# Layer-conditioned residual kernel on one core: moving the transposes of the input tiles from TensorE to 32x32 block loads and VectorE

**Trace summary.** How to read it: one execution, slowest core, us unless ns; L and a number is a source line. 1 busy time by engine, 2 the same in 40 slices (tenths; PEclk the granted TensorE clock), 3 DMA queues, 4 the chain that set the end, 5 groups by cost and what they waited for, 6 DMA issues and landing times.

```text
span 81.6 us, 1252 instructions
## 1 busy us (share of the span) xinstructions
PE 74.9 (92%) x388; PEld 47.2 (58%) x388; DVE 60.0 (74%) x104; ACT 53.9 (66%) x131; POOL 58.9 (72%) x41
## 2 busy tenths in 40 slices
PE   5977999999889999999999999999999999999820
PEld 5634848766776644843664366647538455587700
DVE  1000117869799969899979969998999989988830
ACT  0372256295978279992956999479979496098740
POOL 3006314069989999999999999999799999991000
PEclk9999999999999999999999999999999999999995
DMA  0889899994000000000000000715160430701895
GB/s 19 245 235 298 255 276 365 352 346 135 8 0 0 0 0 4 0 0 8 4 0 0 0 0 0 257 65 192 48 209 0 158 112 0 257 1 48 274 306 144
DMA packets 10734, 9.42 MB, mean 115 GB/s; under 512 B 1060, under 2 KB 10728, under 8 KB 10728
## 3 DMA queue, kind: packets, MB, share of 16 engines
q1 hardware_dynamic: 10352, 9.24, 35.9%
q10 hardware_dynamic: 376, 0.10, 0.5%
HBM read 5.15 MB, written 4.19 MB: 115 GB/s over the span
## 4 chain that ended last, share of the span: by engine, by line
PE 86%; DMA 4%; ACT 3%; DVE 2%; issue 1%; SPq 1%
PE ps_y L743 25%; PE ps_down L711 10%; PE ps_io L686 10%; PE ps_io L697 8%; PE ps_up L731 6%; PE ps_down L718 5%; PE ps_up L732 5%; DMA x_nat<-in_x_dram 4%; PE ps_sum L733 2%; PE ps_y L754 2%; PE ps_up L754 2%; PE ps_sum L743 2%; PE ps_down L743 2%; PE ps_io L673 1%; PE ps_y L787 1%; ACT hT L242 1%
## 5 line engine op out<-in xcount | busy, mean ns | idle before, releaser
L261 ACT ACTIVATE ps_y<-ps_y,vec_cols,demod 128x64 f32<-128x64 f32 x64 | 19.5, 401 | 4.9 <-PE ps_y L743 4.9
L743 PE MATMUL ps_y<-xm,wT 128*128 128x512 f32 x48 | 21.7, 592 | 0.0
L580 POOL TENSOR_TENSOR x_pair<-hT 128x512 f32<-128x512 f32 x8 | 10.2, 1276 | 10.9 <-ACT hT L242 5.7
L595 POOL TENSOR_TENSOR hT<-hT,off_sc 128x1024 f32<-128x1024 f32 x7 | 16.6, 2366 | 0.2
L743 PEld LDWEIGHTS ps_y<-xm,wT 128*128 128x128 f32 x48 | 9.0, 189 | 8.7 <-issue 8.1
L601 POOL TENSOR_TENSOR xm<-hT,style 128x1024 f32<-128x1024 f32 x7 | 13.3, 1905 | 0.3
L586 POOL TENSOR_TENSOR off_sc<-act_sum,up_tab 128x1024 f32<-128x1024 f32 x6 | 11.4, 1905 | 0.6 <-ACT act_sum L255 0.5
L392 DVE TENSOR_TENSOR ps_up<-ps_up,up_tab 128x1024 f32<-128x1024 f32 x8 | 9.8, 1228 | 1.7 <-PE ps_sum L733 1.5
L242 ACT ACTIVATE hT<-ps_io 128x1024 f32<-128x1024 f32 x7 | 7.2, 1030 | 4.1 <-PE ps_io L686 4.1
L405 DVE TENSOR_TENSOR hT<-ps_up,hT 128x1024 f32<-128x1024 f32 x8 | 9.8, 1221 | 0.2
L270 ACT ACTIVATE out_nat<-ps_io,shift 128x1024 f32<-128x1024 f32 (+1 forms) x9 | 8.2, 934 | 2.2 <-PE ps_io L697 1.9
(11 more groups left out here) (105 smaller groups left out, 112.4 us busy)
## 6 DMA issues: line engine op xcount, KB each, us to landing
x_nat<-in_x_dram SPq DMA_DIRECT2D x7, 512.0 KB, 8.3
out_dram<-out_nat SPq DMA_DIRECT2D x5, 512.0 KB, 2.9
out_dram<-out_nat SPq DMA_DIRECT2D x4, 256.0 KB, 2.3
x_nat<-in_x_dram SPq DMA_DIRECT2D x4, 128.0 KB, 2.6
out_dram<-out_nat SPq DMA_DIRECT2D x4, 128.0 KB, 2.4
w_sb<-in_L_cond_weight_dram SPq DMA_DIRECT2D x1, 256.0 KB, 4.9
up_sb<-n_L_cond_up_project_dram SPq DMA_DIRECT2D x2, 64.0 KB, 4.5
aff_sb<-in_L_cond_affine_w_dram SPq DMA_DIRECT2D x1, 128.0 KB, 4.5
```

What stands on the lines that cost most here:

```text
L261: last = act.activation(tokens, tokens, ACT.Relu, bias=vec_cols[:, DC + c:DC + c + 1], scale=demod[:, c, t * TB + b:t * TB + b + 1])
L580: pool.tensor_tensor(x_pair[:, t % 2], hT[:, t, 0], hT[:, t, 1], ALU.add).then_inc(x_paired, 1)
L595: pool.tensor_tensor(hT[:, t], hT[:, t], off_sc[:, t % 2], ALU.add).then_inc(x2_ready, 1)
L743: last = pe.matmul(y_bank(t, o), wT[:, c, o * P:(o + 1) * P], xm[:, t % 3, c], start=(c == 0), stop=(c == DC - 1))
```

**Timings so far.**

| what | value |
|---|---|
| median of 3 runs | 82.2 us (82.1 to 83.29) |
| span of the profiled execution | 81.6 us |
| granted TensorE clock, mean over the span | 0.989 |
| share of the chain that ended last: TensorE, DMA, ScalarE, VectorE | 86%, 4%, 3%, 2% |

**Task.**

```python
# x: (64, 64, 256) f32; cond: (64, 128) f32. Per batch b:
dg, db = cond @ down_gamma, cond @ down_beta          # (64, 64)
ug, ub = cond @ up_gamma, cond @ up_beta              # (64, 256)
down = einsum('bsd,bdh->bsh', x, down_project * dg[:, None] + db[:, None])
up   = einsum('bsh,bhd->bsd', relu(down), up_project * ug[:, None] + ub[:, None])
x2   = x + (up + x)
styles = cond @ (affine_w / sqrt(128)).T + affine_b   # (64, 256)
dcoefs = rsqrt(sum((weight * styles[:, None]) ** 2, axis=2) + 1e-8)
y    = einsum('blc,oc->blo', x2 * styles[:, None], weight) * dcoefs[:, None]
out  = x2 + clip(y + bias, -256, 256)
```

**Patch.** Tiles 1 to 7 of x are loaded as 32x32 blocks: four transfers a tile, each into 32 partitions, in runs of 32 floats (128 bytes). One VectorE instruction a tile transposes each block within SBUF straight into hT, so that TensorE's input transposes, their PSUM space and ScalarE's copies fall away for these tiles. Tile 0 is transposed by TensorE as before. For tiles 0 to 5 the sum over the channels is taken by a product of ones with both chunks of hT, without GpSimd's addition of the chunks; tiles 6 and 7 keep the addition. The freed PSUM bank gives the down projection three places instead of one, and the output transposes now run in two halves of a tile through one bank. Of y's two channel chunks ScalarE scales and clips the first; of the second VectorE scales and ScalarE clips, in tiles 0 to 6 alike. VectorE's scaling of the offset of tile 4 goes to GpSimd. z has a place for each tile, and the orders on all engines are rewritten around this. The loads of x after tile 0 follow the small tables in the queue. A core of the diff:

```diff
-    DEMOD_ON_DVE = (1, 3, 4, 5, 6)
-    OFFSET_ON_DVE = (4,)
+    NATURAL = (0,)
+    PAIRED = (6, 7)
+    SPLIT = ((0, 1), (1, 1), (2, 1), (3, 1), (4, 1), (5, 1), (6, 1))
+    DOWN_BANK = (0, 1, 2, 0, 1, 0, 1, 0)
...
+    rows = x.rearrange("b s d -> (b s) d")
+    x_blocks = rows.rearrange("(t k i) (c q j) -> t q i c k j", i=Q, k=TK, q=P // Q, j=Q)
...
-        ps_io = psum("ps_io", [P, 2 * T])
-        ps_down = psum("ps_down", [P, 2, HT])
+        ps_io = psum("ps_io", [P, T])
+        ps_down = psum("ps_down", [P, 2, T])
...
+            def load_blocks(n):
+                for q in range(P // Q):
+                    part = x_in[q * Q:(q + 1) * Q, n].rearrange("i (c k j) -> i c k j", c=DC, k=TK)
+                    sp.dma_start(part, x_blocks[n, q]).then_inc(x_loaded[n], 16)
...
-            def evacuate_x(t):
-                act.wait_ge(xT_ps, t + 1)
-                act.activation(hT[:, t].rearrange("p c t -> p (c t)"), ps_io[:], ACT.Copy).then_inc(xT_sb, 1)
...
             def demodulate(t, c):
+                act.wait_ge(newton, 4)
...
+            def clip_low(t, c):
+                act.wait_ge(y_scaled[c], split_before(t, c) + 1)
+                act.activation(y_bank(t, c), y_bank(t, c), ACT.Relu,
+                               bias=vec_cols[:, DC + c:DC + c + 1]).then_inc(y_clipped[c], 1)
+
+            def evacuate_out(t, part):
+                act.wait_ge(z_ps, 2 * t + part + 1)
+                blocks = slice(part * TJ // 2, (part + 1) * TJ // 2)
+                act.activation(out_nat[:, t, blocks].rearrange("p j d -> p (j d)"), ps_io[:],
+                               ACT.Identity, bias=shift[:, 1:2], scale=2.0).then_inc(out_ready, 1)
...
+            def transpose_x(t):
+                dve.wait_ge(x_loaded[t], 16 * (P // Q))
+                dve.transpose(hT[:, t].rearrange("p c t -> p (c t)"), x_in[:, t]).then_inc(hT_ready[t], 1)
...
-            def clip_low(t):
-                dve.wait_ge(y_scaled, DEMOD_ON_DVE.index(t) + 1)
-                dve.tensor_scalar(y_bank(t, 1), y_bank(t, 1), vec_cols[:, DC + 1:DC + 2], 0.0, ALU.add,
-                                  ALU.max).then_inc(y_clipped[1], 1)
...
-            pair_x(0)
...
-            pair_x(5)
             pair_x(6)
             pair_x(7)
...
-            def transpose_in(t, outs):
-                pe.wait_ge(x_loaded[t], 16)
...
-                for c in range(DC):
-                    for j in range(TJ):
-                        last = pe.transpose(ps_io[:, c * T + j * P:c * T + (j + 1) * P],
-                                            x_nat[:, t, j, c * P:(c + 1) * P], ident[:])
-                last.then_inc(xT_ps, 1)
...
             def down_project(t):
-                pe.wait_ge(xT_sb, t + 1)
+                wait_hT(pe, t)
+                wait(pe, lo_ready, bank_user_before(t))
...
             def down_sum(t):
-                pe.wait_ge(x_paired, t + 1)
-                for half in range(2):
-                    last = pe.matmul(down_bank(t)[half * H:(half + 1) * H, 1], ones[:], x_pair[:, t % 2, halves(half)],
-                                     start=True, stop=True)
+                for c in range(DC):
+                    for half in range(2):
+                        last = pe.matmul(down_bank(t)[half * H:(half + 1) * H, 1], ones[:, 0:H],
+                                         hT[:, t, c, halves(half)], start=(c == 0), stop=(c == DC - 1))
                 last.then_inc(down_ps, 1)
```

More of the change, by code:

```diff
@@ L11 @@
 P = 128
+Q = 32
 CLAMP = 256.0
@@ L113, in bass_cond_resid @@
         up_hi_ready, up_lo_ready = sem("up_hi_ready"), sem("up_lo_ready")
-        first_xT_ps, first_xT_sb = sem("first_xT_ps"), sem("first_xT_sb")
-        xT_ps, xT_sb = sem("xT_ps"), sem("xT_sb")
+        nat_ps = sem("nat_ps")
+        hT_ready = [sem(f"hT_ready{n}") for n in range(TILES)]
         x_paired = sem("x_paired")
@@ L139, in wait, with wait_hT @@
                 eng.wait_ge(s, count)
[L141 to L147, removed]
+        def wait_hT(eng, t):
+            eng.wait_ge(hT_ready[t], 2 if t in NATURAL else 1)
         def batches(t):
@@ L159, in halves, with x_natural, bank_user_before, split_before @@
             return slice(part * HT, (part + 1) * HT)
+        def x_natural(t):
+            return x_in[:, t].rearrange("p (j d) -> p j d", d=D)
         def down_bank(t):
-            return ps_y[:, 0].rearrange("p (g t) -> p g t", g=2) if t == 1 else ps_down[:]
+            bank = ps_io[:] if DOWN_BANK[t] == 2 else ps_down[:, DOWN_BANK[t]]
+            return bank.rearrange("p (g t) -> p g t", g=2)
+        def bank_user_before(t):
+            users = [n for n in range(t) if DOWN_BANK[n] == DOWN_BANK[t]]
+            return users[-1] + 1 if users else 0
+        def split_before(t, o):
+            return sum((n, o) in SPLIT for n in range(t))
         def y_bank(t, o):
             if t == LAST - 1:
-                return ps_down[:].rearrange("p g t -> p (g t)") if o == 0 else ps_sum[:]
+                return ps_down[:, DOWN_BANK[LAST - 1]] if o == 0 else ps_sum[:]
             return ps_y[:, o]
@@ L185, in _, with load_natural, load_up @@
         def _(sp):
-            for j in range(TJ):
[L187 to L197, removed]
+            def load_natural(n):
+                sp.dma_start(x_natural(n), x_tiles[n]).then_inc(x_loaded[n], 16)
+            def load_blocks(n):
+                for q in range(P // Q):
+                    part = x_in[q * Q:(q + 1) * Q, n].rearrange("i (c k j) -> i c k j", c=DC, k=TK)
+                    sp.dma_start(part, x_blocks[n, q]).then_inc(x_loaded[n], 16)
+            def load_up():
+                for part in range(2):
+                    sp.dma_start(up_sb[part * H:(part + 1) * H, :], up_project).then_inc(up_in, 16)
             def store(n):
@@ L209, in end_store @@
                 sp.dma_start(out_tiles[LAST][:, blocks, cols], out_nat[:, LAST, blocks, cols]).then_inc(out_stored, 16)
+            for j in range(TJ):
+                sp.dma_start(x_natural(0)[:, j], x_tiles[0][:, j]).then_inc(x_block[j], 16)
+            sp.dma_start(dp_sb[:], down_project.rearrange("(c p) h -> p c h", p=P)).then_inc(dp_in, 16)
+            sp.dma_start(aff_sb[:], affine_w.rearrange("(c p) w -> p c w", p=P)).then_inc(aff_in, 16)
+            sp.dma_start(ugb_sb[:, 0], up_gamma).then_inc(ugb_in, 16)
+            sp.dma_start(ugb_sb[:, 1], up_beta).then_inc(ugb_in, 16)
+            load_blocks(1)
+            load_up()
+            load_blocks(2)
+            sp.dma_start(w_sb[:], weight.rearrange("(o p) c -> p o c", p=P)).then_inc(w_in, 16)
+            load_blocks(3)
+            load_blocks(4)
+            load_blocks(5)
+            load_blocks(6)
+            load_blocks(7)
             store(0)
@@ L232, in _, with evacuate_in, evacuate_cond, round_up @@
             act.activation(warm[:], ones[:, 0:1], ACT.Sqrt)
[L234 to L238, removed]
-            def evacuate_x(t):
-                act.wait_ge(xT_ps, t + 1)
-                act.activation(hT[:, t].rearrange("p c t -> p (c t)"), ps_io[:], ACT.Copy).then_inc(xT_sb, 1)
+            def evacuate_in(t, half):
+                act.wait_ge(nat_ps, 2 * NATURAL.index(t) + half + 1)
+                act.activation(hT[:, t, :, halves(half)], ps_y[:, half].rearrange("p (c t) -> p c t", c=DC),
+                               ACT.Copy).then_inc(hT_ready[t], 1)
+            def evacuate_cond():
+                act.wait_ge(condT_ps, 1)
+                act.activation(condT[:], ps_sum[:, 0:B], ACT.Copy).then_inc(condT_sb, 1)
+            def round_up():
+                act.wait_ge(up_in, 32)
+                act.activation(up_hi[:], up_sb[:], ACT.Copy).then_inc(up_hi_ready, 1)
             def relu_high(t):
@@ L310, in _ @@
+            evacuate_cond()
+            evacuate_in(0, 0)
+            evacuate_in(0, 1)
             evacuate_affine()
+            round_up()
             relu_high(0)
-            evacuate_x(2)
+            styles(style_sq, ACT.Square, ssq_ready)
+            evacuate_sum(0)
+            square_weight()
+            styles(style2, ACT.Identity, style_sb)
             relu_high(1)
[L314 to L317, removed]
+            norm_sqrt()
@@ L330, in _ @@
-            demodulate(0, 0)
+            demodulate(1, 0)
             relu_high(4)
+            evacuate_out(0, 0)
             evacuate_sum(3)
-            evacuate_x(6)
-            demodulate(1, 0)
-            evacuate_x(7)
+            evacuate_out(0, 1)
+            clip_low(1, 1)
+            evacuate_sum(4)
             relu_high(5)
-            demodulate(2, 1)
+            evacuate_out(1, 0)
             demodulate(2, 0)
-            evacuate_out(0)
+            evacuate_out(1, 1)
+            clip_low(2, 1)
@@ L340, in _ @@
+            evacuate_sum(5)
             relu_high(6)
-            evacuate_sum(5)
-            evacuate_out(1)
             demodulate(3, 0)
-            evacuate_out(2)
+            evacuate_out(2, 0)
+            clip_low(3, 1)
```

(125 more changed lines are left out.)

285 lines of the change are left out of this document (113 added, 172 removed).

**Outcome.** The kernel now needs 3.6% more time.

The changed kernel takes 84.76 us (median of 4 runs, 84.7 to 85.19), the kernel before 82.15 us (81.47 to 83.29): a ratio of 1.036, 95% interval 1.028 to 1.043. The change makes the kernel slower.

A forecast was written before the change was run, and what follows sets the result against it. TensorE was taken to bound the kernel (74.9 of 81.6 us), VectorE nearly full; TensorE's 5.1 us less would give 77 us, but with VectorE limiting too only half was counted: about 79.6 us, 8 times in 10 between 76.8 and 83.5.

The forecast's parts named there:

- only tile 1 can come late: Loads of x: at 17 ns a packet a tile takes 4.4 us, under the 7.5 us in which a tile is consumed.
- Its rate: Loads of x: 128-byte packets at 17 ns each, as the small packets of q10 took; 256 x 17 ns = 4.4 us a tile.
- Half of TensorE's gain: Whole span: TensorE and VectorE now limit at nearly the same place, so only half of TensorE's 5.1 us shortens the kernel.
- 5.1 us off TensorE: TensorE: input transposes go, 8.4 us less; sums without the paired addition cost 3.3 us more for six tiles.
- the predicted 69.8: TensorE: about 69.8 us of work left of 74.9; with all the relief on the path, the end at 77 us.
- The net addition: VectorE: seven transposes 8 us and two scalings, less five clips and one offset product; 4.4 us more, about 64.4.
- The strongest way to slower: VectorE: a transpose costing twice an addition, 2.4 us, gives some 73 us of work from 9.5 us on; end at 87 us.

**Why the prediction was wrong.**

It forecast 79.6 us from 82.2; the kernel went to 84.76 us, a ratio of 1.036 (interval 1.028 to 1.043).

**The main cause is the late arrival of tile 1.** Loaded in 128-byte runs it lands at 10.83 us. VectorE waits for it with tile 0's work queued behind, TensorE stands still from 9.86 to 12.13 us and then works at a granted clock of 0.50 to 0.55 until 15 us, and GpSimd's first product of the tile loop starts at 18.3 us. With whole-row loads and all else unchanged (the values then in wrong places) it starts at 15.3 us, and the kernel takes 82.32 us, a ratio of 1.000 to the kernel before (interval 0.994 to 1.005). Of these 3 us about 1.5 are the wait itself and 1.6 the work behind it at the lower clock. From that product to GpSimd's last both take the same, 55.8 and 55.9 us, so 3 us at the start are 3 us at the end. They are more than the 2.6 us lost, because with tile 1 in time the loop starts ahead of where the kernel before starts it (about 17.0 us in an execution of usual length, an estimate), and the loop and the end give that back.

The prediction saw this and did not price it: it said that, at 4.4 us a tile, "only tile 1 can come late", and added nothing to the sum. Its rate was right: 28 block transfers, issued from 4.6 us on, keep the queues busy until about 34 us, some 4.2 us a tile, and tiles 2 to 7 are in time. But tile 1 has only the short start on tile 0 ahead of it. That is the step that failed, and in these runs it is the difference between no change and a loss. The clock's part was not in the prediction at all.

The wait is made of the load and of VectorE together. With all tiles in blocks but no transposes on VectorE the kernel took 81.98 us, also a ratio of 1.000 to before (interval 0.990 to 1.010); in its trace TensorE worked slowly on tile 0, came to tile 1 only at 11.90 us and did not wait for it, so that run does not part the two.

The Trainium skill, "DMA: Bandwidth & Descriptors", section "Why small descriptors are slow (HBM only)", says that every packet carries a fixed overhead and every operation its descriptors' bytes, which weigh on small pieces. The trace agrees in the direction: in the same stretch, 12 to 14 us, rows of 1 KB come at 357 GB/s and runs of 128 bytes at 153. No run here parts the two overheads.

**Half of TensorE's gain was to reach the end; none did.** The prediction took 5.1 us off TensorE, set its total against VectorE's, and let half of the relief through. With whole rows, so without the late start, the kernel is no faster than before, although TensorE has 69.7 us of work in it, almost exactly the predicted 69.8 (71.5 in the changed kernel, the rest being the half clock after the gap: 0.9 and 0.8 us more in the two products of tile 1). That agreement is in part luck. The 74.9 us that the sum began with hold about 2.2 us of products that ran slowly in that trace (tile 0's down product 1.98 for 1.08 us later, tile 1's transposes 1.97 for 1.09, tile 0's sum over the channels 0.99 for 0.60), so that the relief at equal rates is nearer 3 us than 5.1, an estimate.

The step that failed is the list of engines that limit: the sum weighed TensorE against VectorE by their totals over the span, and left out GpSimd. From GpSimd's first product of the tile loop to its last the kernel took 55.4 us before and 55.8 after. Before, TensorE was busy for 54.8 us of that stretch and GpSimd for 53.7; after, they are busy for 52.9 and 51.9, and VectorE, with 51.3 for 50.3 us, is full where it counts: 9.8 to 9.9 of every 10 us from 20 to 60 us. GpSimd waits 2.7 us there for VectorE's addition of the up product.

As far as these runs show, three engines stand there at nearly one limit. With the transposes left out VectorE has room, TensorE is full (10.0 and 9.97 of 10 us from 20 to 40 us), and the stretch is 54.7 us. With GpSimd's two additions of chunks left out it is 55.4 us, and GpSimd's wait for VectorE grows from 2.7 to 3.8 us. Taking 6.2 us (five of the seven transposes) from one engine or 2.6 from another won 1.0 and 0.4 us in that stretch. Relief for TensorE, paid for by VectorE, did not shorten it. How the rest of the loop divides among the three, and what the fixed order of instructions adds, was not taken further and stays open.

**VectorE's load was priced about right.** The transpose was put at 1.15 us and took 1.236. The net addition was put at 4.4 us; added up over all its instructions it is 4.7 us (67.9 for 63.2), and as busy time, in which instructions that overlap count once, 2.3 us (62.3 for 60.0). The strongest way to slower that it named, a transpose at twice the price, did not happen.

**The end was not looked at.** From GpSimd's last product to the end it is 8.8 us for 7.95 before. With the two half stores of tile 6 put among the end stores, so that the last store need not queue behind one that was ready long before, it is 8.0 us in the trace; by time that kernel has a ratio of 1.021 to before (interval 1.003 to 1.039), so this part is shown by the trace and not settled by the times. That would be 0.8 us of the 2.6 us lost.

With tile 1 alone in whole rows the profiled execution has the same early start (15.4 us) and a span of 80.1 us, which puts the loss on tile 1 and not on the later tiles. Its times (83.66 us, a ratio of 1.017 to before, interval 1.003 to 1.032) do not settle it, so that the place of the loss is shown by the trace and the size of it by the kernel with all tiles in rows.

**What to carry to other kernels.**

A slower load is hidden only behind work that is already there: price the first tile that uses it by itself, with what queues up behind it on the engine that waits, and keep that tile on the fast load. Before counting on relief for the busiest engine, mark the stretch in which the tiles run in a steady loop and add up the work of every engine in it; where two or three are within a few per cent, as here, expect little from moving work from one to another. Take prices and totals from a stretch in which the engine ran at its usual rate. Cutting the span at one instruction that all versions share (here the first and the last of GpSimd's tile loop) tells at once which stretch has changed.

**What the runs showed of the hardware.**

VectorE transposes the 32x32 blocks of a 128x1024 f32 tile in 1.236 us, the time of an addition of that size (1.220).

Four transfers a tile of 1,024 runs each take 0.6 to 0.96 us to issue in the first 14 us, where the one transfer of 512 whole rows took 0.43 us. So the last quarter of tile 1 is on its way only at 6.95 us, and lands 3.8 us later. With both, the wait in the queue and the slower transfer, tile 1 is there 1.5 us later than in whole rows (10.83 for 9.35 us).

After 2.27 us without a matmul (9.86 to 12.13) TensorE's granted clock was 0.50 to 0.55 from 12 to 15 us, and eight records of a down product took 1.97 us in place of 1.08; after a gap of 0.97 us in the kernel with whole rows it stayed at 1.00. Two other traces with tile 1 in blocks show the same fall, with gaps of 2.71 and 2.84 us (GpSimd's additions left out; the stores in another order). One execution of each of these two kernels, not traced, had a mean granted clock of 1.00 (84.25 and 83.12 us), so it is not shown that the clock falls every time. The Trainium skill, "TensorE: Matmul & The Clock Gate", section "HAM oscillation — how this bites in real kernels", describes the same course: a wait for data lets the clock fall, and the work that waited starts at half rate. The three traces with the long gaps agree.
